# Constant bf16 products on TensorE at its waits in the setup and drain of an adaLN block

**Trace summary.** How to read it: one execution, slowest core, us unless ns; L and a number is a source line. 1 busy time by engine, 2 the same in 40 slices (tenths; PEclk the granted TensorE clock), 3 DMA queues, 4 the chain that set the end, 5 groups by cost and what they waited for, 6 DMA issues and landing times.

```text
span 527.2 us, 10242 instructions
## 1 busy us (share of the span) xinstructions
PE 492.3 (93%) x2511; PEld 365.6 (69%) x2527; DVE 432.5 (82%) x1110; ACT 333.9 (63%) x932; POOL 245.8 (47%) x354
## 2 busy tenths in 40 slices
PE   3899999999999999999999738799999999999996
PEld 2567777777777777777777525577777777777773
DVE  6599999999999999999999978566656666666664
ACT  2246777777777777777777464465655565665653
POOL 3677888787888888888878561000000000000000
PEclk9999999999999999999999968799999999999999
DMA  4093001110111011101111011000001010000001
GB/s 131 0 231 86 21 23 40 42 42 0 42 41 42 1 42 41 41 5 38 42 40 42 2 40 40 1 21 22 20 20 35 4 40 20 20 20 20 20 21 40
DMA packets 25059, 18.96 MB, mean 36 GB/s; under 512 B 2459, under 2 KB 20790, under 8 KB 25014
## 3 DMA queue, kind: packets, MB, share of 16 engines
q1 hardware_dynamic: 25014, 18.44, 11.1%
HBM read 5.85 MB, written 4.19 MB: 19 GB/s over the span
## 4 chain that ended last, share of the span: by engine, by line
POOL 40%; PE 38%; issue 16%; DVE 2%; ACT 1%; DMA 1%; POOLq 1%; SPq 0%; DVEq 0%
POOL kv L394 23%; POOL rstd L375 6%; POOL lo_w L414 5%; PE ps_q L649 2%; PE ps_i L649 2%; PE ps_s L679 2%; PE ps_t L649 2%; PE ps_c L679 2%; PE ps_q L650 2%; PE ps_t L650 2%; PE ps_q L651 2%; PE ps_a L649 2%; PE ps_t L651 2%; PE ps_s L682 2%; PE ps_a L650 2%
## 5 line engine op out<-in xcount | busy, mean ns | idle before, releaser
L531 PE MATMUL ps_c<-kv,tri 128*128 128x384 f32 (+1 forms) x384 | 128.8, 456 | 0.0
L394 POOL TENSOR_TENSOR kv<-qk,v_aug 128x1024 f32<-128x1024 f32 x64 | 126.2, 1972 | 1.3 <-DVE qk L984 1.3
L992 DVE TENSOR_TENSOR prod<-ps_c,qk 128x384 f32<-128x384 f32 x192 | 98.5, 540 | 0.3 <-PE ps_c L534 0.3
L1232 DVE TENSOR_TENSOR hid_lo<-hid,hid_hi 128x512 fp32r<-128x512 f32 x78 | 54.0, 693 | 44.6 <-ACT hid_hi L896 43.5
L531 PEld LDWEIGHTS ps_c<-kv,tri 128*128 128x128 f32 x384 | 64.4, 193 | 30.5 <-issue 12.0
L1035 DVE TENSOR_REDUCE red<-prod 128x144 f32<-128x1152 f32 x64 | 85.0, 1328 | 0.0
L896 ACT ACTIVATE hid_hi<-hid 128x512 fp32r<-128x512 f32 x80 | 50.5, 632 | 47.9 <-DVE hid L1218 44.7
L492 PE MATMUL ps_a<-w_qkv,hT 128*128 128x384 f32 x128 | 53.8, 503 | 0.0
L776 ACT ACTIVATE xn<-x_all,nmr,rstd 128x128 f32<-128x128 f32 x64 | 31.6, 493 | 21.3 <-POOL nmr L380 21.3
L787 ACT ACTIVATE v_aug<-ps_a 128x128 f32<-128x128 f32 x64 | 24.9, 390 | 28.9 <-PE ps_a L492 28.7
L1218 DVE TENSOR_TENSOR hid<-silu_g,ps_i 128x512 f32<-128x512 f32 x40 | 27.5, 688 | 17.5 <-PE ps_i L651 16.7
(11 more groups left out here) (221 smaller groups left out, 1280.4 us busy)
## 6 DMA issues: line engine op xcount, KB each, us to landing
x_all<-in_L_attn_x_dram SPq DMA_DIRECT2D x8, 512.0 KB, 5.8
h_hi<-hi_w SPq DMA_DIRECT2D x16, 256.0 KB, 2.3
h_lo<-lo_w SPq DMA_DIRECT2D x16, 256.0 KB, 2.4
out_dram<-x_all SPq DMA_DIRECT2D x16, 256.0 KB, 2.3
wmod_sb<-in_L_wmod_dram SPq DMA_DIRECT2D x1, 384.0 KB
gl<-L_ffn_expert_gate_w_dram SPq DMA_DIRECT2D x4, 64.0 KB, 4.0
gl<-n_L_ffn_expert_up_w_dram SPq DMA_DIRECT2D x4, 64.0 KB, 3.2
room<-L_ffn_expert_down_w_dram SPq DMA_DIRECT2D x4, 64.0 KB, 2.0
```

Of the source, the lines that this page charges most:

```text
L394: nc.gpsimd.tensor_tensor(kv[:, c2 % 2, :].rearrange("p (m h d) -> p m h d", h=HEADS, m=HD), k_b.broadcast_to(shape), v_b.broadcast_to(shape),
L531: last = mm(ps_c[k][:, 0:w], tri[:], kv[:, c3 % 2, k * BANKW:k * BANKW + w], start=True, stop=True)
L992: V.tensor_tensor(prod[:, cols].rearrange("p (m x) -> p m x", x=P), ps_c[k][:, 0:BANKW].rearrange("p (m x) -> p m x", x=P), qk[:, c3 % 4, ...
L1232: V.tensor_tensor(hid_lo[:, j % 2, :], hid[:, j % 2, :], hid_hi[:, j % 2, :].bitcast(F32), ALU.subtract).then_inc(s["lo_done"], 1)
```

**Old kernel.**

| What | Value |
|---|---|
| Median of 3 runs | 527.77 us (527.51 to 529.08) |
| The profiled execution's own time | 529.05 us |
| Its span in the profile | 527.2 us |
| PE busy | 492.3 us (93%), 2511 instructions |
| DVE busy | 432.5 us (82%) |
| ACT busy | 333.9 us (63%) |
| POOL busy | 245.8 us (47%) |
| Mean granted TensorE clock | 0.979 |

**Reference program.**

```python
mod = (_silu(c) @ wmod).reshape(8, 6, 1, -1)
sa, ca, ga, sb, cb, gb = (mod[:, k] for k in range(6))
ga = (2 * (ga >= 0) - 1) * jnp.maximum(jnp.abs(ga), 0.25)   # gb alike
h = _layernorm(x) * (1 + ca) + sa
# attention: q, k = elu(h W + b) + 1, v = h W + b; per head, over the tokens
s = s + jnp.einsum('bhd,bhm->bhdm', k_i, v_i)
z = z + k_i
value = jnp.einsum('bhd,bhdm->bhm', q_i, s) / (jnp.einsum('bhd,bhd->bh', q_i, z)[..., None] + 1e-06)
x = x + ga * (value @ Wo + bo)
h = _layernorm(x) * (1 + cb) + sb
# experts: scores = sigmoid(h gate_w.T + lb_bias), the top 2 of 8 normalized;
# wmean of expert e = its summed weight / the number of tokens that chose it, over all tokens
y = _mlp(h, expert_gate_w[e], expert_up_w[e], expert_down_w[e])  # silu(h gw.T) * (h uw.T) @ dw.T
out = out + jnp.where(chosen[:, None], y * wmean, 0)
x = x + gb * (out + _mlp(h, shared_gate_w, shared_up_w, shared_down_w))
```

**Patch.** VectorE first sets a tile `busy` of 128 x 512 bf16 to 1. TensorE multiplies it by its own first 128 columns into a bank that nothing else uses at the time: 9, 3 and 2 times in the setup, 3, 3 and 4 times between the first steps of the attention, 3 times behind each of the last four steps of the drain (12 in all), 5 times ahead of the wait for the router, and 12 times ahead of the wait for the scaled down weights. Nothing reads the result. The whole diff:

```diff
--- before.py
+++ after.py
@@ -72,6 +72,7 @@
         ident = sb("ident", [P, P])
         ident_b = sb("ident_b", [P, P], BF16)
         ones_f = sb("ones_f", [P, P])
+        busy = sb("busy", [P, 512], BF16)
         pick = sb("pick", [P, UNITS - 1, 2, I], BF16)
         order = sb("order", [P, E])
         logits = sb("logits", [P, NCH * E])
@@ -195,7 +196,7 @@
         r_loaded = sem("r_loaded")
         w2_loaded = sem("w2_loaded")
         out_stored = sem("out_stored")
-        names = """wT_ps whi_done wlo_done const_ident const_all const_late dve_const gabo_split setup_pe setup_act setup_dve
+        names = """busy_set wT_ps whi_done wlo_done const_ident const_all const_late dve_const gabo_split setup_pe setup_act setup_dve
             xn_done xnT_done hT_done qkv_done v_done exp_done elu_done kv_done C_done qm_done red_done
             qT_ps qT_done ktv_done s_read sbd_done inter_done add_done rec_done norm_done
             valT_ps valT_done y_done x1_done woga_done stat_done agg_done ve_done rstd_done ln_done
@@ -470,15 +471,24 @@
         def _(pe):
             mm = nc.tensor.matmul
 
+            def keep_busy(bank_, k):
+
+                for _ in range(k):
+                    mm(bank_[:], busy[:, 0:P], busy[:], start=True, stop=True)
+
+            pe.wait_ge(s["busy_set"], 1)
+            keep_busy(ps_c[0], 9)
             pe.wait_ge(c_loaded, 32)
             pe.wait_ge(s["const_ident"], 2)
             nc.tensor.transpose(ps_t[:, 0:B], cond_sb[:], ident[0:B, 0:B]).then_inc(s["setup_pe"], 1)
+            keep_busy(ps_c[0], 3)
             pe.wait_ge(s["setup_dve"], 9)
             for k in (0, 1, 3, 4, 5):
                 last = mm(ps_a[:, k * B:(k + 1) * B], wmod_sb[:, ts(k, D)], condT[:, 2, :], start=True, stop=True)
             last.then_inc(s["setup_pe"], 1)
             last = mm(ps_q[0:B, 0:D], condT[:, 2, :], wmod_sb[:, ts(2, D)], start=True, stop=True)
             last.then_inc(s["setup_pe"], 1)
+            keep_busy(ps_c[0], 2)
             pe.wait_ge(s["setup_act"], 3)
 
             def step(b, c):
@@ -602,6 +614,7 @@
                     last = mm(bank_[:, ts(b, D)], spread[:, 4 * half + b, :], g8[:], start=True, stop=True)
             last.then_inc(s["setup_pe"], 1)
             step(0, 2)
+            keep_busy(ps_c[0], 4)
             pe.wait_ge(s["setup_act"], 4)
             pe.wait_ge(s["woga_done"], 2)
             pe.wait_ge(s["dve_const"], 3)
@@ -631,6 +644,9 @@
                 if c == 4:
                     pe.wait_ge(s["norm_done"], NCH)
                     expert_weights(ps_c[2], [(2, u) for u in range(SH)])
+                if c >= 4:
+                    pe.wait_ge(s["whi_done"], 1)
+                    keep_busy(ps_c[0], 3)
 
 
             pe.wait_ge(s["const_late"], 1)
@@ -708,6 +724,7 @@
                     n = b * UPR + i
                     t, u = unit(i)
                     if first_row and i == 2:
+                        keep_busy(ps_x, 12)
                         pe.wait_ge(s["dwhi_done"], 1)
                         pe.wait_ge(s["dwlo_done"], 1)
                     down(n, u, b * 2 + t, t, i, u == SH, u == SH - 1)
@@ -717,6 +734,7 @@
                         gate_up(n + 2, i + 2 - UPR, b + 1)
                     if first_row and i == 1:
 
+                        keep_busy(ps_x, 5)
                         pe.wait_ge(s["router"], ROUTER_OPS)
                         mm(ps_m[:, 0:2 * E], ones_f[:], tot[:], start=True, stop=True).then_inc(s["tot_ps"], 1)
                     if i == 0 and not first_row:
@@ -948,6 +966,7 @@
         def _(dve):
             V = nc.vector
 
+            V.memset(busy[:], 1.0).then_inc(s["busy_set"], 1)
             V.memset(neg1[:], -1.0)
             V.memset(ones_b[:], 1.0)
             V.memset(sel_w[:], 0.0)
```

**Forecast.** Bound, where the change acts, by chains through several engines with TensorE at 1.2 GHz. 3.6 - 0.2 + 2.2 = 5.6 us off 527.8, some likely absorbed: 522.6 us predicted, range 519.6 to 525.8.

**Outcome.** Run time went down by 0.78%.

The changed kernel takes 524.15 us (median of 4 executions, 523.45 to 524.99) against 528.29 us for the kernel before beside it (527.51 to 529.08). The ratio is 0.9922, with a 95% interval of 0.9896 to 0.9948: 4.1 us faster. The forecast was 522.6 us, so the direction was right and the gain is 1.5 us smaller than the sum of 5.6 us.

What follows compares the result with a forecast made beforehand.

Steps and rivals of the forecast that it cites:

- Behind the router: After the router: twelve fillers fit TensorE's 3.24 us wait; eleven products then cost 0.23 us, not 0.43 us, gaining 2.2 us.
- Setup: Setup chain on TensorE at the high clock gains 2.7 us, plus 0.9 us from the first chunk's prefix products: 3.6 us.
- the 2.7 us for two groups of gate products and a projection: Setup: at the high clock, two groups of eight products and one projection take about half of 2.07 + 1.9 + 1.5 us.
- 0.9 us: First chunk after the setup: prefix products shrink, but VectorE, busy 7.76 of 10 us, limits what follows; 0.9 us gained.
- Drain: Logits rounds: fillers delay the last logits; a lifted clock gives first gate products about as much, mostly kept by VectorE; 0.2 us lost.
- The way to the other side: Setup and logits rounds: clock stays low, fillers take 0.43 us each and only delay; about 529.5 us; chance of slower 0.04.

**Why the prediction was right on the direction and in its range, and where its sum was off.**

The main cause of the measured gain is TensorE's clock. The kernel before has a wait of 3.24 us for the scaled down weights, and the first eleven products behind it cost 0.43 us each. Seventeen constant products in that wait and the one before it keep the clock at the high level (2.4 GHz), and most of the same products cost 0.23 us. From the first of them to the end, six traces with the seventeen take 192.28 to 192.36 us, and the two without take 194.29 and 194.66 us. With these products alone the kernel took 526.27 us against 527.56 us, 0.6 to 2.0 us less by its interval, and its trace holds the full 2.0 us. Whether the five or the twelve of them would do alone was not tried.

The rest comes from the setup, and is less certain. In the first trace of the changed kernel TensorE is at the high level from about 14.5 to 17.7 us and for good by 22 us, where the kernel before ran at 1.2 GHz until about 27 us (its first prefix products took 3.55 us, now 1.89 us). The first output projection of the drain for which TensorE waits came 2.90 us earlier; this is called the lead. With the setup's products alone, though, the kernel took 526.36 us against 527.56 us, and the interval of that gain reaches from 0.1 to 2.4 us. The twelve products between the drain's steps cost 1.0 us.

This fits the Trainium skill, TensorE: Matmul & The Clock Gate, section "What's actually happening", which says that "the default state is throttled, and activity releases the throttle". The traces agree in part: eight gate products take 2.07 us in the kernel before and 1.15 us behind constant products in the changed kernel's first trace, but 2.07 us again in its second one, behind the same constant products.

Point by point:

- **Behind the router, a gain of 2.2 us forecast: right, 1.93 us measured.** The forecast was that eleven products lie on the path to the end at the low level, and that twelve constant products fit into the wait. They took 2.75 us there, and the wait that was left was 0.64 us. For the low level in the drain the prediction names the 0.43 us of a product at 333.67 us, which stands behind the router; what shows the level in the drain is the granted clock of 0.50 between 312 and 317 us.
- **Setup, a gain of 3.6 us forecast: mechanism right, size too large.** The term that was mis-sized is the 2.7 us for two groups of gate products and a projection at the high level throughout. In the trace they gave 1.9 us (1.15, 1.05 and 1.34 us for 2.07, 1.91 and 1.49 us), and started 0.64 us late: the memset of the constant tile delays the modulation products by 0.43 us, and three constant products put the next projection back by 0.4 us more. The first prefix products brought 1.66 us where 0.9 us were added for them. The lead comes to 2.90 us. It is no fixed amount, and that this trace comes near the forecast is partly chance: a second trace of the same program has a lead of 1.09 us, traces of kernels with the same setup have 4.18 and 4.29 us, and a kernel with no constant product in its setup has 0.74 us. By the medians the setup's products alone gave 1.2 us, a third of the forecast.
- **Drain, a loss of 0.2 us forecast: direction right, size missed by a factor of four.** The step that failed is that the clock would rise in time for the first gate and up products of the experts and pay for the delay. The second to the sixth of them took 0.63 us each in both kernels. Two of the four groups of three stand on the path, each for 1.29 us at the low level where the kernel before waited 0.46 and 0.68 us. The drain became 1.01 us longer, and the stretch with the first expert products only 0.18 us shorter: a loss of 0.8 us. With the twelve products taken out the drain took 14.43 us, the 14.45 us of before. The medians do not resolve this loss: without the twelve the kernel took 523.97 us, with them 524.15 and 524.54 us.
- **The way to the other side**, that the clock stays low in the setup and the constant products only delay, is not what the medians show. Two of the ten executions of the changed kernel came near it, at 527.42 and 527.45 us; the trace of the first has the gate products at 2.07 us with all constant products in place.

So in this pair of traces 5.6 us became 4.0 us: 0.7 us less from the setup, 0.6 us more lost in the drain and the stretch behind it, and 0.3 us less behind the router.

**What to carry to other kernels.**

Constant products paid where they fit into the wait at the clock that they found there (twelve took 2.75 us in a wait of 3.24 us) and a long run of products on the path followed it; the wait for another engine's scaled weights ahead of the main loop was such a place. Between short dependent steps they stood on the path: two groups of 1.29 us in waits of 0.46 and 0.68 us made the drain 1.0 us longer and gave back 0.2 us. Judge such a change by several executions and cut the traces at common events, since one program's lead out of its setup was 1.1 us in one trace and 2.9 us in the other.

**What the runs showed of the hardware that was not expected.**

- The same instructions behind the same constant products ran at either level from one execution to the next: the modulation products took 2.30 us or 1.28 us, the gate products 1.15 us or 2.07 us. The Trainium skill, TensorE: Matmul & The Clock Gate, section "What's actually happening", says that the number of slow matmuls at a kernel's start varies from run to run. The traces agree.
- The kernel before varies as well, from 526.79 to 529.45 us over eleven executions, and its one trace is of a long execution (529.05 us), so every lead here is measured against a long one.
- The clock column is no proof of a fast clock at a program's start: in the kernel before the window from 20 to 30 us has 1.00, while the projection pair in it went from 1.49 us (at 22.24 us) to 0.81 us (at 28.65 us). Durations of equal products told the level there, the column did not. For the same reason the mean over the whole execution (0.979 before, 0.977 after) does not show the gain.
- The clock could also fall at the start of the drain in one execution and not in another: the four weight transposes took 0.60 us in one trace of the changed kernel and 1.06 us in the other, and the drain 15.46 and 16.32 us. They took 1.06 us in four of the six traces with constant products in the setup, and 0.60 us in both traces without any there. Whether the earlier arrival moves the fall of the clock, and so takes back part of the setup's lead, is not shown by so few traces.
